# A four-layer graph kernel: the sine of the narrow units made by ScalarE as an exponential instead of by VectorE as a product

**Profile.** How to read it: one execution, slowest core, us unless ns; L and a number is a source line. 1 busy time by engine, 2 the same in 40 slices (tenths; PEclk the granted TensorE clock), 3 DMA queues, 4 the chain that set the end, 5 groups by cost and what they waited for, 6 DMA issues and landing times.

```text
span 711.5 us, 12085 instructions
## 1 busy us (share of the span) xinstructions
PE 642.0 (90%) x4906; PEld 532.6 (75%) x4910; DVE 536.1 (75%) x1015; ACT 371.6 (52%) x512; POOL 73.0 (10%) x157
## 2 busy tenths in 40 slices
PE   6999999889987799999999999999869658998997
PEld 3888898789952487878877877888757236897897
DVE  7257777458862699999999999999977275464565
ACT  1315555511123778777787787787321651344342
POOL 3404534310010000000000000000040020000000
PEclk9599999999995899999999999999975555899999
DMA  7999995000000000000000000000069731499800
GB/s 108 102 104 103 106 109 59 1 2 1 2 1 0 0 1 1 1 1 1 1 1 1 1 1 1 1 1 1 1 118 215 158 57 40 94 208 217 181 11 16
DMA packets 7717, 36.10 MB, mean 51 GB/s; under 512 B 1813, under 2 KB 4219, under 8 KB 6011
## 3 DMA queue, kind: packets, MB, share of 16 engines
q0 software_dynamic: 4176, 33.23, 30.4%
q1 hardware_dynamic: 3332, 2.07, 1.1%
q10 hardware_dynamic: 154, 0.03, 0.0%
HBM read 89.67 MB, written 0.85 MB: 127 GB/s over the span
## 4 chain that ended last, share of the span: by engine, by line
DVE 50%; PE 28%; issue 9%; ACT 8%; DMA 4%; POOL 1%; DVEq 0%; POOLq 0%; ACTq 0%; SPq 0%
DVE cosh L1092 7%; DVE sinh L1086 7%; PE lo L906 7%; DVE gain L1102 7%; DVE p_tr L1127 5%; PE hi L853 4%; PE hi L843 3%; DMA out_rows<-o_buf 3%; DVE sinh L1080 2%; PE lo L671 2%; ACT L509 2%; PE hi L763 2%; PE hi L736 2%; PE hi L833 2%; DVE p_dir L1114 2%
## 5 line engine op out<-in xcount | busy, mean ns | idle before, releaser
L763 PE MATMUL hi<-far,near 65*128 65x512 f32 (+1 forms) x220 | 95.2, 559 | 6.3 <-ACT cosh L542 4.4
L785 PEld LDWEIGHTS lo<-xrow,p_dir 128*128 128x128 f32 x728 | 89.2, 192 | 14.9 <-issue 10.0
L785 PE MATMUL lo<-xrow,p_dir 128*128 128x65 f32 x728 | 87.5, 272 | 2.4 <-DVE p_dir L1114 2.2
L607 ACT ACTIVATE w_exp<-hi 128x1024 int16<-128x1024 f32 (+1 forms) x55 | 50.2, 923 | 65.9 <-PE hi L853 65.9
L561 ACT ACTIVATE cosh<-cosh 128x1024 f32<-128x1024 f32 (+1 forms) x52 | 49.4, 951 | 61.0 <-DVE cosh L1092 61.0
L795 PE MATMUL lo<-xrow,p_tr 128*128 128x65 f32 x624 | 78.0, 275 | 0.0
L906 PE MATMUL lo<-s_spl,w_exp 128*128 128x192 bf16 x676 | 73.3, 252 | 1.6 <-DMA s_last<-s_spl 1.3
L795 PEld LDWEIGHTS lo<-xrow,p_tr 128*128 128x128 f32 x624 | 73.8, 192 | 0.0
L1242 DVE TENSOR_SCALAR w_exp<-hi 128x1024 int16<-128x1024 f32 x36 | 44.1, 1225 | 38.1 <-PE hi L853 38.0
L763 PEld LDWEIGHTS hi<-far,near 65*128 65x128 f32 x220 | 39.6, 197 | 43.4 <-issue 25.8
L671 PE MATMUL lo<-z_spl,adj 128*128 128x218 bf16 x676 | 70.8, 263 | 0.8 <-POOL z_spl L372 0.8
(11 more groups left out here) (196 smaller groups left out, 936.1 us busy)
## 6 DMA issues: line engine op xcount, KB each, us to landing
adj<-in_adj_cols POOLq DMA_DIRECT2D x13, 1651.0 KB, 14.5
adj<-in_adj_cols POOLq DMA_DIRECT2D x13, 832.0 KB, 14.9
x_all<-in_x SPq DMA_DIRECT2D x1, 832.0 KB, 4.7
out_rows<-o_buf SPq DMA_DIRECT2D x13, 64.0 KB, 3.1
adj<-sfx SPq DMA_DIRECT2D x13, 13.0 KB
last_a<-in_adj_cols POOLq DMA_DIRECT2D x1, 169.0 KB, 3.9
w1o<-in_w ACTq DMA_DIRECT2D x1, 32.0 KB
w1h<-in_w SPq DMA_DIRECT2D x1, 32.0 KB
```

The costliest lines, as they stand in the source:

```text
L607: act.activation(w_exp[q][:, j:j + n, :].rearrange("p j n -> p (j n)"), exp_ps[k][:, 0:n * CW], ACT.Relu, bias=R_SHIFT).then_inc(exps_read ...
L763: ins = pe.matmul(dist_ps[:, at + to:at + to + w], near[:, i * P:(i + 1) * P], far[:, col:col + w], start=True, stop=True)
L785: ins = pe.matmul(lo[:, at:at + NW], p_dir[u][:, k * P:(k + 1) * P], xrow[:, 2 * s + r, :], start=False, stop=False, skip_group_check=True)
```

**Old kernel.**

- median of 3 runs: 714.28 us (712.48 to 715.67)
- the profiled execution, its time: 713.37 us
- the profiled execution, its span: 711.5 us
- TensorE busy: 642.0 us (90%)
- VectorE busy: 536.1 us (75%)
- ScalarE busy: 371.6 us (52%)

**Computes.**

```python
sub = _mobius_add(-x, y, c)                 # x[:, None], y = x[None, :]
sub_norm = norm(sub)
arg = clip(sqrt_c * sub_norm, 0.0, TANH_CLIP)
log_ij = 2.0 / (sqrt_c * lam_x) * arctanh(arg) * sub / sub_norm
agg = einsum('ij,ijc->ic', adj / deg, log_ij)
```

**Patch.** For odd units (the narrow ones) ScalarE makes a second exponential of the logarithm, with scale +0.5, and writes it to the sine's buffer just ahead of the inverse. VectorE's product runs for the wide units alone. The semaphore that tells of the sine becomes two, one for each kind of unit. All else stays.

```diff
-        sinh_ready = sem("sinh_ready")
+        sinh_ready = [sem(f"sinh_ready{u}") for u in range(2)]
...
                 act.wait_ge(act_step, log_base + t + 1)
+                if t % 2 == 1:
+                    act.activation(sinh[k][:, :], inv[k][:, :], ACT.Exp, scale=0.5, bias=0.5 * LN_STEP * LN2) \
+                        .then_inc(sinh_ready[1], 1)
                 act.activation(inv[k][:, :], inv[k][:, :], ACT.Exp, scale=-0.5, bias=-0.5 * LN_STEP * LN2) \
                     .then_inc(inv_ready, 1)
...
-                dve.tensor_tensor(sinh[k][:, :], sinh[k][:, :], inv[k][:, :], ALU.mult).then_inc(sinh_ready, 1)
+                dve.tensor_tensor(sinh[k][:, :], sinh[k][:, :], inv[k][:, :], ALU.mult).then_inc(sinh_ready[0], 1)
...
-                dve.wait_ge(sinh_ready, t + 1)
+                dve.wait_ge(sinh_ready[t % 2], t // 2 + 1)
...
-                if 1 <= t <= UNITS:
+                if 1 <= t <= UNITS and t % 2 == 1:
                     sine(t - 1)
```

**Effect.** The kernel now needs 2.7% less time.

The changed kernel takes 694.89 us (median; 693.40 to 696.97) against 713.96 us (712.48 to 715.67): ratio 0.9734, 95% interval 0.9695 to 0.9774, so 19.1 us faster. The profiled execution of the changed kernel took 696.97 us with a span of 695.2 us, the slowest of its four.

The account below looks back on a forecast made before the run. The prediction took VectorE to set the pace in layer three, with TensorE close behind as the next limit. Saving 0.5 us in each of 26 row blocks, or 13 us, it forecast 701.5 us, range 693 to 708.

Parts of the forecast that it names:

- The main cause: Layer three: VectorE sets the pace, busy all 25 us; removing its narrow product frees 0.87 us a row block, 22.6 us.
- TensorE becomes the limit: Layer three: with VectorE needing about 10.1 us a row block, TensorE would hold the period at 10.3 to 10.6 us.
- visible gap: TensorE stands still about 0.2 us between transposes and distances, twice a row block; the change could remove this wait.
- estimated overlap: On TensorE, distances that no longer wait may overlap the transposes a little, estimated at 0.15 us twice a row block.
- The saving of 0.5 us in each of 26 row blocks: Layer three's row block, 10.96 us before, shortens by 0.35 to 0.65 us; 0.5 taken, or 13 us in all.
- ScalarE has room: ScalarE's idle 1.59 us ahead of the new exponential's place, 5.83 us in the window, takes in its 0.83 us.
- strongest way to a slower kernel: New exponential delays ScalarE reads releasing TensorE's distances; 0.33 us lost in each of 26, about 723 us; chance of slower 0.04.

**Why the prediction was mostly right, and what it sized wrongly.**

**The main cause, that VectorE set the pace, was right.** The forecast said that the multiply taken from VectorE was 0.87 us a row block on the path. Taking the narrow multiply away without putting the exponential on ScalarE, the kernel took 694.4 us, against 694.9 for the whole change and 713 to 714 before. The 19 us come from VectorE's lost work, and VectorE's pass fell from 10.82 to 9.95 us in that run, by just 0.87.

**That TensorE becomes the limit at 10.3 to 10.6 us a row block was wrong in size and not right in kind.** The block came to 10.10 us. TensorE alone needs 10.03, as shown by the kernel with VectorE's wide multiply left out too (691.1 us, VectorE then waiting for TensorE). The prediction gave TensorE a visible gap of about 0.2 us between transposes and distances and an estimated overlap of 0.15 us, both twice a block. That is 0.70 us, but it counted on only 0.5 of it. Measured at 400 us, the start of the distances moved from 1.00 and 1.04 us behind the start of the transposes to 0.66 us, together 0.72 of the 0.86 us by which the block there shrank. So the estimated overlap was about right: TensorE's idle time as the profile shows it, 0.2 us, was about half of what the hand-over could give.

**What limits the changed kernel is a loop that the prediction didn't see:** VectorE's wide multiply, mask and sum, then eight ScalarE activations in a row, then the wide multiply again. It adds up to 10.10 us, 0.73 us of it the new exponential. With half of TensorE's sums over the transposed gain left out the block stayed at 10.10 us while the clock was up. VectorE's own work (9.95 us, or 10.08 where its masks run in two pieces), TensorE's (10.03) and this loop (10.10) lie within 0.15 us of each other, so none of them alone has much left to give.

**The saving of 0.5 us in each of 26 row blocks was mis-sized.** The prediction started from a block of 10.96 us, read from one about 400 us into the span, where VectorE's masks run in two pieces. Most earlier blocks took 10.82 us, and the mean over 22 was 10.863. It fell to 10.120. The steady saving is 0.743 us a block, above the 0.35 to 0.65 that the prediction allowed, and 16.35 us in 22 blocks instead of 13 in 26. This makes 3.4 of the 6.6 us by which 701.5 us was too high. The first and last blocks and the layers behind add up to almost nothing, 2.8 us more lie between executions that have no trace, and the small rest is in the time that the forecast started from and in rounding. The time still came inside the stated 693 to 708 us, close to its lower end.

**"ScalarE has room" held only together with the removal.** With the exponential added and VectorE's multiply kept, the block grew from 10.82 to 11.17 us while the clock was up: the multiply waited 0.26 us for the inverse that now stands behind the exponential. The size, 0.35 us, is near the 0.33 us a block that the prediction gave to its strongest way to a slower kernel, but by luck: there TensorE was to run out of slack, and here VectorE's multiply started 0.34 us later. What it didn't foresee is the clock: TensorE then fell to 1.2 GHz for the rest of the loop and the kernel took 883.4 us. In the change itself no such thing happens in the steady loop: VectorE's narrow multiply is gone, so nothing of VectorE waits for the narrow inverse at that place, and TensorE has no idle time there (25.00 of 25 us at 2.4 GHz). That this is what kept the clock up is argued, not tried.

The new activation itself cost what the rows before have for the same form, 827 ns for 768 columns. The Trainium skill's page "ScalarE: Activation LUTs", section "What ACT_TABLE_LOAD costs", gives 186 ns and 0.833 ns a column for an activation with immediate scale and bias. By these figures 768 columns make an estimate of 826 ns: the trace agrees.

**What to carry to other kernels.**

Moving work from a full engine to a half idle one pays by the gap to the next limit, and that limit may be a loop across engines rather than an engine: walk the timeline once around, from a result back to the instruction that waits for it, with the new instruction in its place in the queue. Don't take a pipelined TensorE's idle share as its slack; compare start to start of the same hand-over with and without a wait. And be wary of a change that only adds to a helper's queue: here TensorE waited up to 0.86 us in a block after that change, its clock then fell, and the kernel took 883 us instead of 714. That the wait caused the fall is not shown.

**What the runs showed that was not expected.**

TensorE's clock fell after short waits. The kernel before kept 2.4 GHz through the loop with 24.1 to 24.5 of 25 us busy in its windows from 300 to 475 us. With the added exponential alone, TensorE waited up to 0.86 us in a block ahead of its distances and then fell to 1.2 GHz near 285 us; with half of its sums over the transposed gain left out it waited 1.03 us in each block, kept 2.4 GHz from 250 to 330 us, and then fell as well. No run shows what in these waits made the difference: with the added exponential TensorE was busy 24.60 of 25 us from 250 to 275 us, no less than in the kernel before. Neither came back within the steady loop: at half the clock TensorE was busy all the time and itself the limit, at 19.41 and 16.85 us a block. Both came back after the last distances, while TensorE ran eight matmuls of 512 columns that the kernel has there only to hold the clock (676 to 678 and 588 to 590 us); whether such matmuls inside the loop would have brought it back sooner was not tried. The kernel with half of those sums left out took 802.4 us, 107 more than with them. The Trainium skill's page "TensorE: Matmul & The Clock Gate", section "What's actually happening", says that the array's clock passes a gate with two levels; the trace agrees, with 0.50 and 1.00 in the clock column. The runs add that in these two kernels the low level lasted about 390 and 255 us, past the loop's last distances.

The fill, the first row blocks, varies along with the clock: the third row block's wide gain came at 261.44 us in the changed kernel, where the clock was at 0.50 up to 247 us, and at 255.44 us in the kernel with VectorE's wide multiply left out too, where it was at 1.00 from 235 us on.
